# A mixture of experts' up projection with turned operands, from a copied set of weights

### Which function is being tuned?

```python
scores = jnp.einsum('btd,ed->bte', x, gate_w)
topk_scores, topk_idx = jax.lax.top_k(scores, TOP_K)          # TOP_K = 2, E = 8
topk_probs = jax.nn.softmax(topk_scores, axis=-1)
...
h12 = jnp.einsum('btd,ehd->bteh', x, w12)                     # D = 256, 2 * H = 1024
h1, h2 = (h12[..., :H], h12[..., H:])
hidden = jax.nn.silu(h1) * h2
expert_out = jnp.einsum('bteh,edh->bted', hidden, w3)
y = jnp.sum(total_probs[..., None] * expert_out, axis=-2)
```

### Which lines change?

The up projection is written with its operands exchanged: the expert's weights are the stationary operand, in pieces of 128 x 128, and the turned rows the moving one, so the hidden values come out as hidden columns by tokens, and the f32 transposes of the hidden values are gone. For that VectorE copies the weights of each block's expert (4096 f16 values in each partition) into one of two windows, at an address from a register, since the two parts of the weights now lie beside each other in one tile. The programs of all engines are written out; the expert of a block is read in batches of eight, without checks of its range; a gather reads its indices where they lie and waits for its own slot alone. Of `silu` and `hidden` there is one buffer each instead of two.

```diff
-        W12H = sbm("w12_high", [P, E, DC, 2 * H], F16)
-        W12L = sbm("w12_low", [P, E, DC, 2 * H], F16)
+        W12 = sbm("w12_parts", [P, E, 2, DC, 2 * H], F16)
+        W12H, W12L = W12[:, :, 0, :, :], W12[:, :, 1, :, :]
...
-        idx = sb("block_tokens", [P, 2], U32)
         zg = sb("z_gathered", [P, 2, 2 * D], F16)
         zT = sb("z_turned", [P, 2, 2 * D], F16)
-        s = sb("silu", [P, 2, H])
-        g = sb("hidden", [P, 2, H])
+        win = sb("w12_of_block", [P, 2, 2, DC, 2 * H], F16)
+        s = sb("silu_T", [P, H])
+        g = sb("hidden_T", [P, H])
         gh = sb("hidden_T_high", [P, 2, H], F32R)
         gl = sb("hidden_T_low", [P, 2, H], F32R)
         ye = sb("expert_out", [P, 2, D])
...
+        def block_expert(eng, j):
+            _, found = nc.values_load_multi_w_load_instructions(
+                blk_exp[0:1, j:min(j + READ, NB)], engines=(eng,), min_val=0, max_val=E - 1,
+                skip_runtime_bounds_check_because="the table holds counts of ends passed, limited to E - 1 by a minimum")
+            return [bass.ds(e, 1) for e in found]
...
-                def gather(j, u, i2):
-                    after(pool, z_in[u], 8 * i2)
-                    pool.tensor_copy(idx[:, u:u + 1], tok_idx[:, bass.ds(j, 1)]).then_inc(idx_made, 1)
-                    after(pool, zt_made, i2)
-                    apart(pool, idx_made, j + 1)
+                for j in range(NB):
+                    u = j % 2
+                    after(pool, zt_made, j - 1)
+                    after(pool, z_in[u], 8 * (j - u))
                     pool.indirect_dma_start(zg[:, u, :], None, z_dram[:, :],
-                                            bass.IndirectOffsetOnAxis(ap=idx[:, u:u + 1], axis=0)).then_inc(z_in[u], 16)
-                for j in range(2):
-                    gather(j, j, 0)
-                with pool.Fori(1, NB // 2) as i:
-                    for u in range(2):
-                        gather(2 * i + u, u, 2 * i)
-                gather(NB - 1, 0, NB - 1)
+                                            bass.IndirectOffsetOnAxis(ap=tok_idx[:, j:j + 1], axis=0)).then_inc(z_in[u], 16)
...
-                def expert(j):
-                    return bass.ds(pe.value_load(blk_exp[0:1, j:j + 1], min_val=0, max_val=E - 1), 1)
-                def up(j, u, e):
-                    pe.wait_ge(zt_kept, j + 1)
-                    for half, freed, made in ((0, s_made, h1_made), (1, g_made, h2_made)):
-                        after(pe, freed, j - 1)
-                        n = 0
-                        for c in range(DC):
-                            for part, w in ((0, W12L), (0, W12H), (1, W12H)):
-                                k = part * DC + c
-                                mm = pe.matmul(PS[:, 1 + half + 2 * u, :], zT[:, u, k * P:(k + 1) * P],
-                                               w[:, e, c, half * H:(half + 1) * H].rearrange("p a h -> p (a h)"),
-                                               start=(n == 0), stop=(n == 3 * DC - 1))
-                                n += 1
-                            if half == 0 and c == 0 and 2 <= j < NB - 1:
-                                es.append(expert(j + 1))
+                def may_go_up(j):
+                    if j < NB:
+                        pe.wait_ge(win_made, j + 1)
+                        after(pe, s_made, j - 1)
+                        after(pe, g_made, j - 1)
+                        pe.wait_ge(zt_kept, j + 1)
+                def up(j, u):
+                    for half, made in ((0, h1_made), (1, h2_made)):
+                        for hc in range(HC):
+                            at = half * H + hc * P
+                            n = 0
+                            for c in range(DC):
+                                for zp, wp in ((0, 0), (1, 0), (0, 1)):
+                                    k = zp * DC + c
+                                    mm = pe.matmul(PS[:, 1 + half + 2 * u, hc * P:(hc + 1) * P],
+                                                   win[:, u, wp, c, at:at + P], zT[:, u, k * P:(k + 1) * P],
+                                                   start=(n == 0), stop=(n == 3 * DC - 1))
+                                    n += 1
                         mm.then_inc(made, 1)
-                def turn_g(j, u):
-                    after(pe, gl_made, j)
-                    pe.wait_ge(g_made, j + 1)
-                    for c in range(HC):
-                        mm = pe.transpose(PS[:, 5, c * P:(c + 1) * P], g[:, u, c * P:(c + 1) * P], ident[:, :])
-                    mm.then_inc(gt_made, 1)
                 def down(j, u, e):
                     pe.wait_ge(gl_made, j + 1)
                     after(pe, ye_made, j - 1)
                     n = 0
@@ -1096,22 +1072,24 @@
                                            w[:, e, c, :].rearrange("p a d -> p (a d)"),
                                            start=(n == 0), stop=(n == 3 * HC - 1))
                             n += 1
+                            if n == 3 * HC - 2:
+                                may_go_up(j + 2)
                     mm.then_inc(y_made, 1)
-                es = [expert(j) for j in range(3)]
-                for j in range(2):
-                    turn_z(j, j)
-                    up(j, j, es[j])
-                for j in range(NB + 1):
+                turn_z(0, 0)
+                may_go_up(0)
+                up(0, 0)
+                turn_z(1, 1)
+                may_go_up(1)
+                for j in range(NB):
                     u = j % 2
-                    if j < NB:
-                        turn_g(j, u)
+                    if j % READ == 0:
+                        e = block_expert(mybir.EngineType.PE, j)
+                    if j + 1 < NB:
+                        up(j + 1, 1 - u)
                     if j + 2 < NB:
                         turn_z(j + 2, u)
-                    if j >= 1:
-                        down(j - 1, 1 - u, es[j - 1])
-                    if j + 2 < NB:
-                        up(j + 2, u, es[j + 2])
+                    down(j, u, e[j % READ])
...
                 def silu(j, u):
-                    apart(act, h1_made, j + 1)
-                    after(act, g_made, j - 1)
-                    act.nop(nofuse=True)
-                    a.activation(s[:, u, :], PS[:, 1 + 2 * u, :], ACT.Silu, scale=blk_inv[:, bass.ds(j, 1)])\
+                    after(act, g_made, j)
+                    act.wait_ge(h1_made, j + 1)
+                    a.activation(s[:, :], PS[:, 1 + 2 * u, :], ACT.Silu, scale=blk_inv[:, j:j + 1])\
                         .then_inc(s_made, 1)
-                def part_g(j, u):
+                def round_g(j, u):
                     after(act, y_made, j - 1)
-                    act.wait_ge(gt_made, j + 1)
-                    a.activation(gh[:, u, :], PS[:, 5, :], ACT.Copy).then_inc(gh_made, 1)
+                    act.wait_ge(g_made, j + 1)
+                    a.activation(gh[:, u, :], g[:, :], ACT.Copy).then_inc(gh_made, 1)
...
+                keep_zt(0, 0)
+                silu(0, 0)
+                keep_zt(1, 1)
+                round_g(0, 0)
+                for j in range(NB):
+                    u = j % 2
+                    if j + 1 < NB:
                         silu(j + 1, 1 - u)
-                    if not (isinstance(j, int) and j == NB):
-                        part_g(j, u)
-                    if more2:
+                    if j + 2 < NB:
                         keep_zt(j + 2, u)
-                    if not (isinstance(j, int) and j == 0):
-                        keep_y(j - 1, 1 - u)
-                steps(act, first, step)
+                    if j + 1 < NB:
+                        round_g(j + 1, 1 - u)
+                    keep_y(j, u)
...
+                def hold(j, u):
+                    if j % READ == 0:
+                        e[:] = block_expert(mybir.EngineType.DVE, j)
+                    after(dve, h2_made, j - 1)
+                    v.tensor_copy(win[:, u, :, :, :].rearrange("p a c h -> p (a c h)"),
+                                  W12[:, e[j % READ], :, :, :].rearrange("p b a c h -> p (b a c h)")).then_inc(win_made, 1)
                 def hidden(j, u):
-                    after(dve, gt_made, j - 1)
+                    after(dve, gl_made, j)
                     dve.wait_ge(s_made, j + 1)
                     dve.wait_ge(h2_made, j + 1)
-                    v.scalar_tensor_tensor(out=g[:, u, :], in0=PS[:, 2 + 2 * u, :], scalar=blk_inv[:, bass.ds(j, 1)],
-                                           in1=s[:, u, :], op0=ALU.mult, op1=ALU.mult).then_inc(g_made, 1)
-                def part_g(j, u):
+                    v.scalar_tensor_tensor(out=g[:, :], in0=PS[:, 2 + 2 * u, :], scalar=blk_inv[:, j:j + 1],
+                                           in1=s[:, :], op0=ALU.mult, op1=ALU.mult).then_inc(g_made, 1)
+                def rest_g(j, u):
                     after(dve, y_made, j - 1)
                     dve.wait_ge(gh_made, j + 1)
```

(77 more changed lines are left out.)

### Where does the old version spend its time?

How to read it: one execution, slowest core, us unless ns; L and a number is a source line. 1 busy time by engine, 2 the same in 40 slices (tenths; PEclk the granted TensorE clock), 3 DMA queues, 4 the chain that set the end, 5 groups by cost and what they waited for, 6 DMA issues and landing times. The chain is left out here.

```text
span 843.3 us, 17531 instructions
## 1 busy us (share of the span) xinstructions
PE 654.1 (78%) x4174; PEld 479.0 (57%) x4187; DVE 481.9 (57%) x1479; ACT 439.6 (52%) x813; POOL 295.4 (35%) x465
## 2 busy tenths in 40 slices
PE   3776786435699999999999999961667755778774
PEld 2676676435366667666676766741555533445553
DVE  5887788387123323233232332327788876999994
ACT  3587667440344444444444444421445545989893
POOL 1144434323222222222222222217666404455531
PEclk9879788555799999999999999995678896999999
DMA  6666552400012111121112111124344200000111
GB/s 190 185 195 193 162 160 73 143 0 0 26 58 63 52 57 51 58 63 51 58 51 59 61 51 57 51 75 144 106 115 127 92 13 1 14 33 31 37 38 51
DMA packets 52092, 64.13 MB, mean 76 GB/s; under 512 B 6360, under 2 KB 45280, under 8 KB 52032
## 3 DMA queue, kind: packets, MB, share of 16 engines
q1 hardware_dynamic: 45552, 45.64, 16.9%
q0 software_dynamic: 6480, 17.70, 7.4%
HBM read 45.63 MB, written 17.69 MB: 75 GB/s over the span
## 5 line engine op out<-in xcount | busy, mean ns | idle before, releaser
L1170 DVE SCALAR_TENSOR_TENSOR hidden<-banks,blk_inv,silu 128x512 f32<-128x512 f32 x71 | 53.3, 751 | 227.7 <-PE banks L1074 221.2
L1074 PE MATMUL banks<-w_high,z_turned 128*128 x568 | 170.3, 382 | 0.0
L1029 POOL DMA_INDIRECT z_gathered<-z_rows,block_tokens x71 | 69.8, 983 | 249.9 <-PE banks L1058 222.7
L1074 PE MATMUL banks<-w_low,z_turned 128*128 x284 | 109.9, 387 | 2.7 <-ACT z_turned L1124 2.6
L1130 ACT ACTIVATE silu<-banks,blk_inv 128x512 f32<-128x512 f32 x71 | 48.8, 688 | 79.0 <-PE banks L1074 79.0
L1095 PE MATMUL banks<-w_low,hidden_T_high 128*128 x284 | 86.0, 303 | 0.2 <-DVE hidden_T_low L1176 0.2
L1074 PEld LDWEIGHTS banks<-w_high,z_turned 128*128 128x128 f16 x568 | 55.9, 98 | 47.2 <-issue 1.9
L1095 PE MATMUL banks<-w_high,hidden_T_high 128*128 x284 | 80.0, 282 | 0.0
L1095 PE MATMUL banks<-w_high,hidden_T_low 128*128 x284 | 79.8, 281 | 0.0
L1137 ACT ACTIVATE hidden_T_high<-banks 128x512 fp32r<-128x512 f32 x71 | 42.6, 600 | 63.9 <-PE banks L1086 62.9
L1274 POOL DMA_INDIRECT expert_rows_in<-expert_rows,row_places x64 | 63.7, 996 | 30.7 <-issue 22.1
(11 more groups left out here) (241 smaller groups left out, 1606.9 us busy)
## 6 DMA issues: line engine op xcount, KB each, us to landing
w_rows<-in_L_ffn_w SPq DMA_DIRECT2D x24, 512.0 KB, 4.1
expert_rows<-expert_out SPq DMA_DIRECT2D x71, 128.0 KB, 1.7
c_in<-in_ctx SPq DMA_DIRECT2D x64, 128.0 KB, 2.7
x_rows<-in_x SPq DMA_DIRECT2D x32, 128.0 KB, 2.2
z_rows<-z_parts SPq DMA_DIRECT2D x32, 128.0 KB, 3.3
out<-rows_out SPq DMA_DIRECT2D x32, 128.0 KB, 1.7
w_ffn_rows<-in_L_ffn_w SPq DMA_DIRECT2D x2, 1024.0 KB, 6.6
z_gathered<-z_rows,block_tokens POOLq DMA_INDIRECT x71, 2.8
```

Of the source, the lines that this page charges most:

```text
L1029: pool.indirect_dma_start(zg[:, u, :], None, z_dram[:, :], bass.IndirectOffsetOnAxis(ap=idx[:, u:u + 1], axis=0)).then_inc(z_in[u], 16)
L1074: mm = pe.matmul(PS[:, 1 + half + 2 * u, :], zT[:, u, k * P:(k + 1) * P], w[:, e, c, half * H:(half + 1) * H].rearrange("p a h -> p (a h)" ...
L1170: v.scalar_tensor_tensor(out=g[:, u, :], in0=PS[:, 2 + 2 * u, :], scalar=blk_inv[:, bass.ds(j, 1)], in1=s[:, u, :], op0=ALU.mult, op1=ALU. ...
```

### What were the times without the change?

| what | before |
|---|---|
| median of 3 runs | 847.96 us (844.51 to 852.26) |
| profiled execution's own time | 845.22 us |
| its span | 843.3 us, 17531 instructions |
| TensorE matmul (PE) busy | 654.1 us (78%) |
| TensorE weight load (PEld) busy | 479.0 us (57%) |
| VectorE (DVE) busy | 481.9 us (57%) |
| ScalarE (ACT) busy | 439.6 us (52%) |
| GpSimd (POOL) busy | 295.4 us (35%) |
| 300 to 400 us: PE, DVE, ACT busy | 100.00, 30.31, 45.02 us |
| granted clock there, of 2.4 GHz | 1.00 |

### What was predicted before the run?

The prediction took TensorE to bound the experts: blocks going from 4.78 to 4.38 us save 28 us over 71 blocks, and batched expert reads give back some 4 us. From 848 us it forecast 824 us, range 806 to 850.

### What happened to the run time?

The kernel now needs 3.1% less time.

The changed kernel takes 820.15 us (median of 4 runs, 816.99 to 828.27) against 846.53 us before (median of 4): a ratio of 0.969, 95% interval 0.961 to 0.978, or some 26 us less.

A forecast was written before the change was run, and what follows sets the result against it.

The forecast's parts named there:

- the four f32 transposes of the hidden values left TensorE: In each block of the experts, the change takes 0.44 us of f32 transposes off TensorE.
- TensorE bounds the stage, before and after: In the experts TensorE has no pause; one block follows the other every 4.78 us, then every 4.38 us.
- The exchanged up projection costs hardly more: In each block, 48 matmuls of 128 columns at 0.056 us make 2.67 us, against 2.63 us before.
- VectorE has room for the copy: In each block, VectorE's copy of 4096 values may take 2.94 us beside 1.44 us of other work; estimated some 1.2 us.
- the bad case that the prediction named: A copy at the rows' pace, 4.5 us: VectorE's 5.94 us set the block, the kernel takes 930 us; slower had chance 0.17.
- Reading the experts in batches gives back some 4 us: Reading the experts in nine batches on TensorE may give back some 4 us, a guess that no row carries.
- The gathers are not waited for: In the experts nothing waits for the gathers, so starting them earlier is worth little; no size given.

### Why was the prediction right?

The prediction was 824 us, the measured time 820.15 us; it forecast 28 us saved and some 4 us given back, and 26 us came. The main cause is the one it named: the four f32 transposes of the hidden values left TensorE, which bounds the stage. The four in a block are 0.44 us. Put back into the changed kernel with nothing waiting for them, they lengthened the mean block from 4.43 to 4.87 us, again 0.44 us, and the kernel to 852.3 us, a ratio of 1.001 (0.997 to 1.005) to the kernel before.

- *TensorE bounds the stage, before and after.* Right. It was busy all of the time from 300 to 400 us before and 99.55 of 100 us after, while VectorE went from 30.31 to 56.82 us and ScalarE from 45.02 to 52.39 us without harm. Its weight loads went from 69.25 to 98.17 us; no run parts whether they or the matmuls would bound the new form.
- *The exchanged up projection costs hardly more.* Right: the prediction worked out 2.67 us from a run of eight short matmuls with weight loads in another stage, and 2.69 us were measured. Forty-eight matmuls of 128 columns, each with its own weight load, take 2.85 us from the first start to the last end, and one alone 0.22 us, so they follow each other in (2.85 - 0.22) / 47 = 0.056 us. The Trainium skill, "TensorE: Matmul & The Clock Gate", in "Back-to-back issue gap", gives some 81 ns as the sustained distance of such pairs and some 56 ns as the distance without the weight loads; the trace does not agree with the first, and the pairs here ran at the second. The row of the same kernel was the better source.
- *VectorE has room for the copy.* Right, and it was the step that could have failed. The copy took 1.22 us where up to 2.94 us were free, the forecast block of 4.38 us less 1.44 us of VectorE's other work. The same copy by an operation of two sources took 4.42 us, near the 4.5 us that the prediction feared from the pace of VectorE's operations in the kernel before; VectorE then set a block of 5.75 us and the kernel took 914.47 us. So the bad case that the prediction named is real, and its price of 930 us was near. What parted the two was the form of the operation. The Trainium skill, "VectorE: DVE Perf Modes", in "The perf-mode tier table", gives 693 ns for 2048 values of such a copy; the estimate of some 1.2 us for 4096 that the prediction worked out from it agrees with the 1.22 us measured.
- *Reading the experts in batches gives back some 4 us.* Mis-sized, and only half of the account. The eight batches inside the stage cost 2.7 us together, 0.27 us for most. But the kernel before had paid for its own reads: with the programs, reads and gathers of the change and the old up projection, a block went from 4.80 to 4.73 us and the kernel to 0.993 of its time (0.990 to 0.997). The prediction took 4.78 us for the old block from one stretch of the timeline and did not see that blocks of 4.75 us alternate with blocks of 4.8 to 4.9 us. Nearly all of the 0.07 us is the old reads: 61 of 64 blocks were 4.42 to 4.44 us and the pause of their read in the weight loads, 0.32 to 0.48 us, of which some 0.30 us cost nothing. So the forecast's sum came out near although one saving in it was not seen: the 2.63 us that it took for the old up projection held a part of the read, and the same matmuls without it take 2.60 us.
- *The gathers are not waited for.* Right as far as it goes: in the changed kernel a gather took 1.61 us of GpSimd instead of 0.98 us, and TensorE was still busy for 99.55 of 100 us. That gathers become slower the prediction did not foresee; nothing here waited for it.

The account per block: the rest of the change won 4.80 - 4.73 = 0.07 us, the exchange 4.73 - 4.43 = 0.30 us. Of the exchange, 0.44 us came from the transposes, 0.09 us went to the up projection (2.69 us instead of 2.60 us) and 0.04 us to the batches (2.7 us over 71 blocks). 71 blocks of 0.37 us are 26 us, what was measured.

### What carries over to other kernels?

Where one engine is full, write down what each of its operations takes in a period and look for the one whose only use is to bring data into another layout: here an exchange of the matmul's operands made the layout come out right, and the transposes could go. The price moves to another engine, here a copy of the weights on VectorE; it costs nothing as long as that engine's sum stays under the period of the full one (here some 2.7 of 4.4 us), so price the copy by its exact form before relying on it. Look too at work on the full engine's own instruction stream, such as reading a register: beside matmuls of 512 columns most of its pause cost nothing here, beside those of 128 columns nearly all of it counted.

### What did the runs show of the hardware?

A register read on TensorE stops its weight loads for a while, and how much of this shows in the time differs between the two kernels. In the kernel before, whose matmuls in the up projection follow each other in 0.22 us, some 0.30 us of each read's pause of 0.32 to 0.48 us cost nothing; 0.12 us of them stand between any two loads there. In the changed kernel, with 0.056 us between matmuls, a read in the same place stopped the loads for 0.12 us and lengthened the block by 0.11 us, and a batch of eight reads stopped them for 0.30 us in most blocks that had one and lengthened these by 0.27 us. That short matmuls cover less of a pause fits these numbers, but no run varied their length alone. The batches left no pause and no mark when the old up projection was kept, where they stand ahead of that projection's waits and not behind them; which of the two differences counts there is open. Why the pause varies from block to block is open too.

A gather on GpSimd is held up by a copy on VectorE. Three gathers of the changed kernel:

```profile
216.17 0.95 POOL L1018 DMA_INDIRECT z_gathered<-z_rows,tok_idx  x1 [0.86 <-PE banks L1038]
221.64 0.95 POOL L1018 DMA_INDIRECT z_gathered<-z_rows,tok_idx  x1 [4.52 <-PE banks L1038]
...
425.11 1.76 POOL L1018 DMA_INDIRECT z_gathered<-z_rows,tok_idx  x1 [2.74 <-PE banks L1038]
```

The first meets no copy, the second one that begins 0.67 us behind it, the third one that begins 0.41 us behind it. Of its 71 gathers, the four that met no copy, or one that began at least 0.67 us behind them, took 0.95 us; the other 67 took 1.53 to 1.77 us. The median time from issue to landing rose from 2.8 to 3.7 us. With the changed gathers but the old up projection, and so without a copy, 70 of the 71 gathers took 0.94 or 0.95 us: it is the copy that slows them, and not their new program. In the kernel with the copy of 4.42 us, the gathers that began well inside a copy show what happens; VectorE's two first copies and the gathers over them:

```profile
217.59 8.76 DVE L1145 SCALAR_TENSOR_TENSOR w_of_block<-w_parts 128x4096 f16 x2 [1.50 <-issue]
218.83 4.01 POOL L1018 DMA_INDIRECT z_gathered<-z_rows,tok_idx  x1 [0.30 <-issue]
223.14 4.03 POOL L1018 DMA_INDIRECT z_gathered<-z_rows,tok_idx  x1 [0.30 <-issue]
```

The second copy ends at 226.35 us and the second gather at 227.17 us, 0.8 us after it. With the plain copy it is the same: where the transposes were put back, most gathers begin 0.14 us inside a copy, take 1.90 us and end 0.8 us after it. The Trainium skill, "SBUF — State Buffer", in "Who interferes with whom", says that a plain copy in its fast form and GpSimd share a pair of ports which one of them holds for a whole instruction; that a gather begun inside a copy ends only after it agrees with that, and that it is ports no run here shows. It cost nothing here: the rows whose gather begins at 425.11 us have landed by about 425.11 + 3.7 = 428.8 us, by the median time, and TensorE turns them at 433.2 us, two blocks after it has turned the ones before in this buffer (424.45 us).
